# Third expert weights split once into two float32r parts, kept in DRAM and fetched per tile, and the experts' output product in three passes

### Which function is being tuned?

```
def swiglu(x, w1, w2, w3):
    h = x @ w1
    return h * jax.nn.sigmoid(h) * (x @ w2) @ w3
...
top_v, top_i = jax.lax.top_k(gate_out, TOP_K)       # TOP_K = 2 of EXPERTS = 8
...
out = jax.vmap(one_expert, in_axes=(0, 0, 0, 2))(ew1, ew2, ew3, w).sum(0)
out = out + swiglu(x, sw1, sw2, sw3)
```

### Which lines change?

The w3 of each expert is loaded raw into one of two buffers during the shared expert's part, split by ScalarE (high part) and VectorE (low part), and both parts (1 MB per expert) are stored to a scratch tensor in DRAM. The split of expert weights moves from the fourth to the second chunk of a group, except in the first group. For every tile SyncE's queue fetches both parts of its expert's w3 (128 rows of 8 KB) into a ring of four buffers, the first two of which lie where the raw weights and the parts were and the other two where the shared expert's x was. The load waits for the output product of the tile four before. The gated values are split too (a new VectorE subtraction per tile, behind x_lo), and the output product becomes 12 passes in place of 4 float32 products. SyncE's loop over the shared units is unrolled.

```diff
+    k.w3 = nc.dram_tensor("w3_scratch", (E * P, 2 * H0 // P * D), F32, kind="Internal").ap()
...
-        held3 = s.sb("held3", [P, E * W3])
+        held3 = s.sb("held3", [P, 4, 2 * W3])
...
-        w3 = nc.alloc_sbuf_tensor_at("expert_w3", [P, E * W3], F32, offset=w3_at)
-        shared_place = Placed(nc, "shared", w3_at + 4 * (E // 2) * W3, 4 * (E // 2) * W3)
+        w3 = nc.alloc_sbuf_tensor_at("expert_w3", [P, 4, 2, W3], F32R, offset=w3_at)
+        w3_raw = nc.alloc_sbuf_tensor_at("expert_w3_raw", [P, 2, W3], F32, offset=w3_at)
+        w3_parts = nc.alloc_sbuf_tensor_at("expert_w3_parts", [P, 2, W3], F32R, offset=w3_at + 8 * W3)
+        shared_place = Placed(nc, "shared", w3_at + 16 * W3, 16 * W3)
...
+        def split_at(stage):
+            return lambda t: stage(t) if t.slot % CH == (CH - 1 if t.index < CH else 1) else None
...
         @block.sync
-            pipeline(sp, UNITS, DEPTH, WIDTH,
-                     lambda at: run(at, (LOAD, at_chunk(load, 0)), (STORE, at_chunk(store, CH - 1)),
-                                    (HIDDEN, at_chunk(load_x1, 1))))
+            def store_w3(e):
+                sp.wait_ge(r.w3_lo, e + 1)
+                sp.dma_start(k.w3[e * P:(e + 1) * P, :], w3_parts[:, :, :].rearrange("p i n -> p (i n)").bitcast(F32)
+                             ).then_inc(w3_stored, 16)
+
+            pipeline_flat(UNITS, DEPTH, WIDTH,
+                          lambda at: run(at, (LOAD, at_chunk(load, 0)), (STORE, at_chunk(store, CH - 1)),
+                                         (HIDDEN, at_chunk(load_x1, 1)),
+                                         (STORE, at_chunk(lambda t: group(t) < E - 1 and store_w3(group(t)), CH - 1))))
...
                 sp.wait_ge(q.h2_done, UNITS)
-                for e in range(E // 2, E):
-                    sp.dma_start(w3[:, e * W3:(e + 1) * W3].rearrange("p (c n) -> p c n", c=CH),
-                                 a["L0_ffn_ew3"][e].rearrange("(c p) n -> p c n", p=P)
-                                 ).then_inc(w3_rest_loaded, 16)
...
-            pipeline(sp, TILES, E_DEPTH, 4, lambda at: run(at, (11, store_y), (3, load_ids)),
-                     extra={7: finish_shared})
+            def load_w3(t):
+                i = t.slot
+                expert = plan_at(sp, 1, t, E - 1)
+                if t.after(4):
+                    sp.wait_ge(r.y_done, t.before(4))
+                elif t.index == 0:
+                    sp.wait_ge(w3_stored, 16 * E)
+                sp.dma_start(w3[:, i, :, :].rearrange("p i n -> p (i n)").bitcast(F32),
+                             k.w3[bass.ds(expert * P, P), :]).then_inc(w3_here[i], 16)
+
+            pipeline(sp, TILES, E_DEPTH, 4, lambda at: run(at, (11, store_y), (3, load_ids), (5, load_w3)),
+                     extra={5: lambda: store_w3(E - 1), 7: finish_shared})
...
         @block.gpsimd
-                if e < E // 2:
-                    pool.dma_start(w3[:, e * W3:(e + 1) * W3].rearrange("p (c n) -> p c n", c=CH),
-                                   a["L0_ffn_ew3"][e].rearrange("(c p) n -> p c n", p=P)).then_inc(w3_loaded, 16)
+                if e >= 2:
+                    pool.wait_ge(r.w3_lo, e - 1)
+                pool.dma_start(w3_raw[:, e % 2, :].rearrange("p (c n) -> p c n", c=CH),
+                               a["L0_ffn_ew3"][e].rearrange("(c p) n -> p c n", p=P)).then_inc(w3_loaded[e % 2], 16)
...
         @block.tensor  (out)
-                expert = chosen[(t.slot + E_OUT) % 4]
-                pe.wait_ge(r.g_copied, t.count)
+                pe.wait_ge(r.g_lo, t.count)
+                pe.wait_ge(w3_here[t.slot], t.round * 16 + 16)
...
-                    mm = pe.matmul(y_ps[:, i, 0:D], gatedT[:, i, c * P:(c + 1) * P],
-                                   w3[:, bass.ds(expert * W3 + c * D, D)],
-                                   start=(c == 0), stop=(c == CH - 1))
+                    mm = three_passes(pe, y_ps[:, i, 0:D], [part[:, i, c * P:(c + 1) * P] for part in gatedT],
+                                      [w3[:, t.slot, part, c * D:(c + 1) * D] for part in range(2)],
+                                      start=(c == 0), stop=(c == CH - 1))
...
         @block.scalar  (weights_hi)
+                        act.wait_ge(w3_loaded[e % 2], e // 2 * 16 + 16)
+                        if e:
+                            act.wait_ge(w3_stored, 16 * e)
+                        act.activation(w3_parts[:, 0, :], w3_raw[:, e % 2, :], ACT.Copy).then_inc(r.w3_hi, 1)
...
-                                         (HIDDEN, at_chunk(weights_hi, 3))))
+                                         (HIDDEN, split_at(weights_hi))))
...
-                act.activation(gatedT[:, i, :], g_ps[:, :], ACT.Copy).then_inc(r.g_copied, 1)
+                act.activation(gatedT[0][:, i, :], g_ps[:, :], ACT.Copy).then_inc(r.g_hi, 1)
...
         @block.vector  (weights_lo)
+                        dve.wait_ge(r.w3_hi, e + 1)
+                        dve.tensor_tensor(w3_parts[:, 1, :], w3_raw[:, e % 2, :], w3_parts[:, 0, :].bitcast(F32),
+                                          ALU.subtract).then_inc(r.w3_lo, 1)
...
-                                         (HIDDEN, make_plan), (OUT, at_chunk(weights_lo, 3))))
+                                         (HIDDEN, make_plan), (OUT, split_at(weights_lo))))
...
-            pipeline(dve, TILES, E_DEPTH, 4, lambda at: run(at, (11, copy_y), (8, gate), (6, x_lo)))
+            def g_lo(t):
+                i = t.slot % 2
+                dve.wait_ge(r.g_hi, t.count)
+                dve.tensor_tensor(gatedT[1][:, i, :], g_ps[:, :], gatedT[0][:, i, :].bitcast(F32),
+                                  ALU.subtract).then_inc(r.g_lo, 1)
+
+            pipeline(dve, TILES, E_DEPTH, 4,
+                     lambda at: run(at, (11, copy_y), (8, gate), (6, x_lo), (8, g_lo)))
```

More of the change, by code:

```diff
@@ L1259, in experts @@
         gated = overlay("gated", [P, 2, H0])
-        gatedT = overlay("gatedT", [P, 2, H0])
+        gatedT = [overlay(f"gatedT{i}", [P, 2, H0], F32R) for i in range(2)]
         y = overlay("y", [P, 4, D])
@@ L1274, in experts @@
         weights_loaded = [s.sem(f"weights_loaded{e}") for e in range(E)]
-        w3_loaded = s.sem("w3_loaded")
-        w3_rest_loaded = s.sem("w3_rest_loaded")
+        w3_loaded = [s.sem(f"w3_loaded{i}") for i in range(2)]
+        w3_stored = s.sem("w3_stored")
+        w3_here = [s.sem(f"w3_here{i}") for i in range(4)]
         q = Named()
@@ L1289, in experts @@
             "turned h1_done h2_done act_ready gated_ready")
-        (r.g_turned, r.g_copied, r.y_done, r.y_ready) = s.sems(
-            "g_turned g_copied y_done y_ready")
+        (r.g_turned, r.g_hi, r.g_lo, r.y_done, r.y_ready, r.w3_hi, r.w3_lo) = s.sems(
+            "g_turned g_hi g_lo y_done y_ready w3_hi w3_lo")
         E_HIDDEN, E_OUT, E_DEPTH = 7, 9, 11
@@ L1449, in turn_gated @@
                 if t.after(1):
-                    pe.wait_ge(r.g_copied, t.before(1))
+                    pe.wait_ge(r.g_lo, t.before(1))
                 for c in range(CH):
@@ L1463, in out @@
                     pe.wait_ge(q.added, GROUPS * SUB)
-                if not t.after(1):
-                    pe.wait_ge(w3_loaded, 16 * (E // 2))
-                    pe.wait_ge(w3_rest_loaded, 16 * (E // 2))
                 for c in range(CH):
-                    mm = pe.matmul(y_ps[:, i, 0:D], gatedT[:, i, c * P:(c + 1) * P],
-                                   w3[:, bass.ds(expert * W3 + c * D, D)],
-                                   start=(c == 0), stop=(c == CH - 1))
+                    mm = three_passes(pe, y_ps[:, i, 0:D], [part[:, i, c * P:(c + 1) * P] for part in gatedT],
+                                      [w3[:, t.slot, part, c * D:(c + 1) * D] for part in range(2)],
+                                      start=(c == 0), stop=(c == CH - 1))
                 mm.then_inc(r.y_done, 1)
```

### Where does the old version spend its time?

How to read it: one execution, slowest core, us unless ns; L and a number is a source line. 1 busy time by engine, 2 the same in 40 slices (tenths; PEclk the granted TensorE clock), 3 DMA queues, 4 the chain that set the end, 5 groups by cost and what they waited for, 6 DMA issues and landing times. The chain is left out here.

```text
span 1644.8 us, 29709 instructions
## 1 busy us (share of the span) xinstructions
PE 1405.4 (85%) x8304; PEld 1238.9 (75%) x8305; DVE 898.5 (55%) x2317; ACT 628.1 (38%) x1320; POOL 553.1 (34%) x914
## 2 busy tenths in 40 slices
PE   5998899971399999999999944888888896699998
PEld 5997898871388878888888834787877885588887
DVE  6877667651266532222222223566666653588787
ACT  2565445430144422222222312453434432444443
POOL 4665677674200011111111107665555421000000
PEclk7998879975699999999999975798989988799999
DMA  4221422121454321111111122112121102221110
GB/s 125 86 66 59 65 54 62 53 58 21 155 177 153 94 89 47 49 51 51 45 51 51 45 72 71 40 55 65 49 59 54 48 27 60 88 71 47 58 58 26
DMA packets 116343, 109.21 MB, mean 66 GB/s; under 512 B 30512, under 2 KB 104301, under 8 KB 116237
## 3 DMA queue, kind: packets, MB, share of 16 engines
q1 hardware_dynamic: 100733, 76.45, 16.2%
q0 software_dynamic: 11936, 30.07, 6.1%
q10 hardware_dynamic: 3568, 1.47, 0.3%
HBM read 68.66 MB, written 38.97 MB: 65 GB/s over the span
## 5 line engine op out<-in xcount | busy, mean ns | idle before, releaser
L1381 POOL DMA_INDIRECT expert_x<-xn_scratch,expert_ids x72 | 68.2, 947 | 347.9 <-PE expert_x_ps L1423 150.6
L1468 PE MATMUL expert_y_ps<-expert_w,expert_gatedT 128*128 x576 | 136.3, 380 | 1.0 <-DVE expert_y L1622 1.0
L134 PE MATMUL expert_h_ps<-expert_w_hi,expert_xT 128*128 x288 | 120.3, 418 | 0.0
L2533 DVE SCALAR_TENSOR_TENSOR dense_acc<-dense_y_ps,kept_gates,dense_acc 128x256 f32<-128x256 f32 x256 | 106.6, 477 | 21.0 <-PE dense_y_ps L136 18.6
L1626 DVE TENSOR_TENSOR expert_xT<-expert_x_ps,expert_xT 128x256 fp32r<-128x256 f32 x72 | 30.6, 425 | 156.0 <-ACT expert_xT L1538 156.0
L136 PE MATMUL expert_h_ps<-expert_w_hi,expert_xT 128*128 x288 | 114.0, 396 | 0.0
L1468 PEld LDWEIGHTS expert_y_ps<-expert_w,expert_gatedT 128*128 128x128 f32 x576 | 103.8, 190 | 12.5 <-issue 1.4
L135 PE MATMUL expert_h_ps<-expert_w_lo,expert_xT 128*128 x288 | 113.1, 393 | 0.0
L1615 DVE TENSOR_TENSOR expert_gated<-expert_h_ps,expert_act_h 128x512 f32<-128x512 f32 x72 | 49.8, 692 | 115.8 <-PE expert_h_ps L136 115.8
L520 POOL TENSOR_TENSOR cross_shifted<-cross_masked,cross_rowmax 128x1232 f32<-128x1232 f32 x32 | 72.0, 2251 | 65.3 <-DVE cross_rowmax L993 63.0
L134 PE MATMUL expert_h_ps<-shared_xT,shared_w 128*128 128x512 f32 x128 | 50.8, 396 | 46.7 <-DVE shared_xT L1562 46.7
(11 more groups left out here) (300 smaller groups left out, 4391.9 us busy)
## 6 DMA issues: line engine op xcount, KB each, us to landing
y_scratch<-expert_y SPq DMA_DIRECT2D x72, 128.0 KB, 1.9
expert_w_lo<-in_L_ffn_ew POOLq DMA_DIRECT2D x16, 512.0 KB, 5.0
cross_x<-in_x SPq DMA_DIRECT2D x32, 128.0 KB, 2.6
cross_x_again<-in_x SPq DMA_DIRECT2D x32, 128.0 KB, 2.4
x_scratch<-cross_x SPq DMA_DIRECT2D x32, 128.0 KB, 2.8
xn_scratch<-cross_xn SPq DMA_DIRECT2D x32, 128.0 KB, 5.9
xn1T_scratch<-cross_xn1T SPq DMA_DIRECT2D x32, 128.0 KB
shared_xT<-xn1T_scratch SPq DMA_DIRECT2D x8, 512.0 KB, 3.8
```

The costliest lines, as they stand in the source:

```text
L134: pe.matmul(out, left[0], right[0], start=start, stop=False, skip_group_check=True)
L1381: pool.indirect_dma_start(out=x[:, i, :], out_offset=None, in_=k.xn[:, :], in_offset=bass.IndirectOffsetOnAxis(ap=ids[:, i:i + 1], axis=0) ...
L1468: mm = pe.matmul(y_ps[:, i, 0:D], gatedT[:, i, c * P:(c + 1) * P], w3[:, bass.ds(expert * W3 + c * D, D)], start=(c == 0), stop=(c == CH - 1))
L2533: ins = dve.scalar_tensor_tensor(out=acc[:, g, j, :], in0=y_ps[:, j, 0:D], scalar=k.gates[:, bass.ds(tile(t, j) * X + e, 1)], in1=so_far, ...
```

### How fast was the old version?

| what | value |
|---|---|
| median of 3 runs | 1634.2 us |
| profiled execution, own time | 1646.63 us |
| profiled execution, span | 1644.8 us |
| TensorE matmul busy | 1405.4 us (85%) |
| TensorE weight load busy | 1238.9 us (75%) |
| VectorE busy | 898.5 us (55%) |
| ScalarE busy | 628.1 us (38%) |
| GpSimd busy | 553.1 us (34%) |
| output product of the routed experts (L1468), 576 instructions | 136.3 us busy, 380 ns each, from 589.8 to 963.0 us |

### Faster or slower?

The kernel now needs 4.3% more time.

The kernel after takes 1707.11 us (median of 4, 1702.6 to 1710.3) beside 1635.95 us before (median of 4, 1634.1 to 1640.84): ratio 1.0426, 95% interval 1.0395 to 1.0457. It is slower by about 70 us, where 21 us less had been forecast.

The account below looks back on a forecast made before the run. TensorE was taken to bound the 72 tiles (busy 98.00 of 100 us). Terms: -22 us output product, -3 us tiles' start, +4 us shared-part stalls, so -21 us: 1613 us, range 1600 to 1630.

Parts of the forecast that it names:

- half a us of TensorE stall in each of 8 groups, 4 us in all: Shared expert's part: added w3 split, with ScalarE waiting for the previous store, costs TensorE 4 us over 8 groups.
- what the passes cost: Tiles' output product: twelve passes of 256 columns take 1.42 us against 1.73 us plain float32, saving 0.31 us a tile.
- that the fetch keeps up: Tiles: fetching 1 MB per tile adds a DMA share of 0.61 to 0.17, tight but issued some three steps ahead.
- The strongest rival: Tiles: fetches with gathers reach only about 200 GB/s, a tile takes about 5.8 us, kernel near 1675 us; 0.11 for slower.
- 72 tiles save 22 us: Tiles: the cheaper output product saves 0.31 us of TensorE time per tile, paid in full, so 22 us over 72 tiles.
- about 3 us saved: Start of the tiles: moving the last expert's weight split two chunks earlier removes most of TensorE's 3.58 us idle time.

### Why was the prediction wrong?

**The cause of the measured outcome.** The change made the kernel about 70 us slower, for the most part because ScalarE, in the shared expert's part, waited for a store that was issued late. The part (from the first addition to x1s, where the shared expert's output is added up, to the first transposition of a tile) grew from 115.3 to 170.7 us. ScalarE splits w3 into one buffer, so it must wait until the previous expert's parts have left it, and the activations that TensorE waits for stand behind that split in ScalarE's order. The store of those parts stood in SyncE's order behind another store, which waits for the end of a group, and behind a load that waits for that other store to land. It was issued 9.6 us after the parts were ready (505.1 to 514.68 us), and ScalarE stood still for 36.2 us in 7 waits. With that one issue moved ahead of the two others, and nothing else changed, ScalarE waited 1.1 us in all, TensorE's waits for the shared expert's gated values fell from 44.2 to 14.3 us, the part took 132.4 us (38.3 of the 55.4 us gone), and the whole kernel fell from a ratio of 1.0426 to before (1.0395 to 1.0457) to one of 1.0140 (1.0074 to 1.0206).

**The step that failed most: "half a us of TensorE stall in each of 8 groups, 4 us in all".** This was the price that the prediction put on the added split work and on ScalarE's wait for the previous store. It named that wait and gave it next to nothing, without following SyncE's order to see when the store could be issued. A group became 7.7 us longer (24.5 us by the distance of ScalarE's copies of w3; 16.8 us before, four chunks of 4.19 us), the part 55.4 us. Three shares of it were measured: the store's place 38.3 us; the split work itself 13.8 us (with it left out for seven of eight experts, and the store already moved, the part took 118.6 us and not 132.4); 3.3 us that remain. The second is also larger than the 4 us forecast. A copy of 1.06 us and a subtraction of 1.22 us were added to engines that were busy only 45% (ScalarE, 22.63 of 50 us) and 62% (VectorE, 30.94 of 50) there before, from 480 to 530 us. But they stand in order in front of the activation and the gating that TensorE waits for: a busy share did not say how much delay that chain bears. With the store moved, TensorE's waits for the gated values were 14.3 us with this work and 6.2 us without it (2.8 us before the change).

The long waits also cost clock. The timeline of the kernel after, TensorE in the last chunks of the shared part, and the window around an earlier wait, of 6.16 us, that ended at 501.76:

```profile
622.81 0.58 PE L134 MATMUL expert_y_ps<-shared_w,expert_gated_s 128*128 128x256 f32 x1 [4.20 <-DVE expert_gated_s L1597]
623.19 0.41 PE L135 MATMUL expert_y_ps<-shared_w,expert_gated_s 128*128 128x256 f32 x1
623.41 0.41 PE L136 MATMUL expert_y_ps<-shared_w,expert_gated_s 128*128 128x256 f32 x1
...
497.80:504.70 6.90, 2.94 (x13) 2.94 (x14) 5.51 (x6) 2.26 (x4) 0.00 (x0) 0.51 0.11 42
```

After an idle time of 4.20 us the passes start 0.21 us apart, where they start 0.12 us apart at the full clock, and around the other wait the granted clock is 0.51: both are the lower of the two levels of 1.2 and 2.4 GHz. Of TensorE's waits in this part the seven of 4.2 to 6.9 us were each followed by such a stretch; after three of 0.9 to 1.3 us the passes started 0.12 us apart. The mean granted clock was 0.87 to 0.88 from 430 to 590 us; with the store moved it was 0.96 to 1.00 from 440 to 580 us. The Trainium skill, TensorE: Matmul & The Clock Gate, section "HAM oscillation — how this bites in real kernels", describes this pattern: an engine that waits between short stretches of matmuls starts each of them at the throttled clock. This trace agrees for the seven long waits.

**Right: what the passes cost, and that the fetch keeps up.** The twelve float32r passes start 0.12 us apart, 1.42 us for a product, against 1.73 us of the plain float32 product. Three tiles out of four took some 4.86 us in place of 5.17, the 0.31 us of the forecast. The fetches brought the DMA engines to 250 GB/s at a share of 0.76, close to the 0.78 forecast. The strongest rival, that the fetches would hold TensorE up and the kernel end at 1675 us, was wrong in its mechanism though its time was nearer: with only 64 KB of each 1 MB fetched, the tiles took 373.0 us against 373.3 with all of it (the store's place moved in both).

**The step that failed second: "72 tiles save 22 us".** The prediction multiplied the 0.31 us by 72, as if TensorE went straight from one tile to the next, and put what happens between turns of its loop at nothing. The tiles saved 2.9 us. Once per four tiles TensorE reads the experts of the next tiles into registers, six reads, and jumps back in its loop. Before, that left it idle 0.40 us; after, 1.51 us, 17 times, which takes back about 19 us. So four tiles took 21.16 us in place of 21.31, where 1.24 us less had been forecast. DMA traffic is not the reason: with most of the fetch left out, at 61 GB/s, the idle time was 1.51 us too. Nor is the loading of instructions, of which no packet moved from 700 to 950 us. The branch is a smaller part: with TensorE's loop over the tiles unrolled, 1.0 us was left. The reads are the larger one: two of the six had become useless, since w3 is now addressed by its place in the ring of four buffers. Without these two, and with the store's issue moved, the idle time was 0.43 us, the tiles took 355.4 us in place of 373.3, and the kernel came to a ratio of 1.0041 to before (1.0007 to 1.0075), where with six reads it was 1.0140. So most of the forecast gain of the passes (18.3 us against the 373.7 of before) was there, and hidden behind two dead reads. Why the same six reads cost 1 us more behind the new product than behind the old one is not settled. It may be that TensorE's instruction stream has less time to run ahead, as four tiles need 1.24 us less of TensorE. That fits what is seen (unrolled, the old product leaves no idle time and the new one 1 us), but no run isolated it.

**The tiles' start: "about 3 us saved".** It did not come. VectorE's split of the last expert no longer stood in the way, but from the first transposition of a tile to the first output product it took 15.5 us (630.9 to 646.4), as before (15.4 us); TensorE now ran at the lower clock there, waited 1.02 us for x and 1.40 us for a gather.

**Not in the prediction at all: the dense experts' stage,** which the change does not touch. From its first hidden product to the end it took 230.5 us before and 231.5 us with the old kernel unrolled; in the kernels with the change it took 236.0 to 239.2 us. In these VectorE stands still for 2.9 to 4.3 us twice, one turn of its loop apart, waiting for no engine or semaphore that the profile shows. The timeline of VectorE, after and then before:

```profile
1562.70 0.69 DVE L2575 TENSOR_TENSOR dense_h<-dense_h 128x512 fp32r<-128x512 f32 x1 [3.49 <-issue]
...
1621.48 0.69 DVE L2575 TENSOR_TENSOR dense_h<-dense_h 128x512 fp32r<-128x512 f32 x1 [3.40 <-issue]
...
1568.16 1.27 DVE L2533 SCALAR_TENSOR_TENSOR dense_acc<-dense_y_ps,kept_gates,dense_acc 128x256 f32<-128x256 f32 x3 [1.62 <-issue]
```

The kernel before has an idle time of this kind too, but only of 1.62 us. The same instructions run in the same loop, only at another place in VectorE's program, which the change made longer. The view of the DMA queues shows one packet of instructions in each of the two idle times after (1559.21 to 1562.70 and 1618.08 to 1621.48 us), and one just ahead of the idle time before (view from 1566.0 to 1568.16 us; the idle time starts at 1566.54):

```profile
q14 instruction: 1, 0.01, 0.6%
...
q14 instruction: 1, 0.01, 0.6%
...
q14 instruction: 1, 0.01, 0.9%
```

The packets start at 1560.8, 1619.6 and 1566.1 us, and VectorE goes on 1.9, 1.9 and 2.1 us later. The Trainium skill, Runtime: NRT & Kernel Launch, section "Instruction fetch mechanics", says that instructions are fetched in blocks of 16 KiB and that a taken branch to a block not at hand must wait for its fetch. This trace agrees with such a wait, though not with the size: the packets of this queue are 8 KB each. So VectorE most likely waits for code, and longer where the block ends at a worse place in the loop. That is argued from the traces, as other engines' code may come by the same queue and no run moved the loop alone.

### What carries over to other kernels?

When a buffer is freed by a DMA, find the issue of that DMA in its queue's order and follow every wait ahead of it. Here one issue behind two others cost 38 us, more than the 21 us that the whole change was to gain. Work added to an engine that is half idle still costs if it stands ahead of what the bottleneck waits for: 2.3 us a group on two such engines cost 2.0 us a group. When operands move from register addressing to fixed slots, take out the register reads that served them, since with them the faster product saved 2.9 us and without them 18.3.

### What did the runs show of the hardware?

- Reading the plan into TensorE's registers is not free and not hidden: in the same loop, four reads per four tiles left 0.43 us of idle time and six left 1.51 us; the 1.08 us between them is nearly all of what the faster product gives in four tiles (4 x 0.31 = 1.24 us).
- 1 MB per tile in rows of 8 KB, fetched at 250 GB/s beside the gathers, did not slow TensorE: 92.44 us busy in 100, and 92.45 us with 61 GB/s.
- TensorE's waits of 4.2 to 6.9 us were each followed by passes 0.21 us apart in place of 0.12, at a granted clock of 0.5; after waits of 0.9 to 1.3 us in the same part the passes stayed 0.12 us apart.
- Code that was not changed became 4.5 to 8.7 us slower in a later stage, with VectorE idle by 2.9 to 4.3 us twice and an 8 KB packet of instructions moving in the idle time, 1.9 us before it ended.
